# A causal mask moved from TensorE's sums to GpSimd's affine select, in a kernel of four layers on 8 cores

### Which function is being tuned?

```python
x = x + attn_a(layernorm(x))     # x: 4 x 1024 x 256; 32 query heads of 8, 8 key/value heads
x = x + ffn(layernorm(x))
x = x + attn_b(layernorm(x))
x = x + ffn(layernorm(x))

# attn_a, per key/value head: three softmaxes over the same queries, joined by gates
c_out = softmax(q @ ck.T) @ cv                 # compressed keys, one for each 16 tokens
f_out = softmax(rq @ rk[own + 8 selected blocks of 16].T) @ v   # "fine", causal inside the own block
s_out = softmax(rq @ rk[window of 64 and the 64 before].T) @ v
out   = g0 * c_out + g1 * f_out + g2 * s_out
```

### What does the change do?

The triangle is no longer added on PE. After ACT's exponential, POOL sets the entries above the diagonal of the same buffer to zero with one `affine_select` for each masked bank, 12 banks in each unit (4 `h` with 512 elements in each partition, 8 `f` with 256), and PE's product with the values waits for this. The banks of a query tile that need it come first among its fine banks. POOL's order of work becomes a plan of its own, with its output steps 15 or 18 banks after the last bank of a tile. Some positions of the other plans move by a bank. In the head of the kernel the last two of the four writes of split queries (`write_queries`) are issued after the loads of unit 1, and the load of unit 0 in the place where they were.

```diff
+def write_queries(sp, S, A, i, parts):
+    f, n = Q_ORDER[i]
+    sp.dma_start(S["qd"][:, f * P:f * P + P, GRP * n:GRP * n + GRP].rearrange("s p t -> p s t"),
+                 parts).then_inc(A["s_qd"][f], 16)
...
                 load_compressed(sp, I, S, A, 0)
-                write_queries(2)
 
                 sp.wait_ge(dve.sem, dve.at(0, "cklo"))
                 for row, part in enumerate(K_PARTS):
                     sp.dma_start(A["Kc"][DA * row:DA * row + DA], cks[:, part]).then_inc(A["s_cmp"], 16)
-                write_queries(3)
+
+                sp.wait_ge(A["s_kd"], 32)
+                load_unit(sp, I, S, A, 0)
...
-           + [("f", 2 * kt + gp) for kt in range(2 * T + 1) for gp in range(2)] + [("h", 2 * T + 1)]]
+           + [("h", 2 * T + 1)] + [("f", 2 * kt + gp) for kt in (2 * T, *range(2 * T)) for gp in range(2)]]
...
-        local, fine = mine[:3], mine[3:]
-        out += [local] + [fine[i:i + 4] for i in range(0, len(fine), 4)]
+        local, diagonal, fine = mine[:3], mine[3:6], mine[6:]
+        out += [local, diagonal] + [fine[i:i + 4] for i in range(0, len(fine), 4)]
...
+MASKED = [k for k, b in enumerate(A_BANKS) if b[1] == "h" or (b[1] == "f" and b[2] // 2 == 2 * b[0])]
...
-TURN_AT, TURN_APART, AHEAD, AHEAD_FIRST = 18, 7, 9, 5
+TURN_AT, TURN_APART, AHEAD, AHEAD_FIRST = 18, 7, 10, 5
...
-LOCAL_AT = [k for k in VALUES_AT if k >= NBANK - AHEAD][:QT // 2]
+LOCAL_AT = sorted(VALUES_AT)[-(QT // 2):]
...
+def pool_plan():
+    maxima = [e for e in A_PLAN if not e[1].startswith("turn") and e[1] != "O"]
+    plan = []
+    for n, (at, tag, u, _) in enumerate(maxima):
+        if tag == "imp":
+            plan.append(((maxima[n + len(SEL_PACE)][0] + 3 if u > 1 else -1), "select", u, 0))
+    plan += [(NBANK * u + k + 1, "mask", u, k) for u in range(UA) for k in MASKED]
+    plan += [(NBANK * u + LAST_BANK[T] + OUT_AFTER[T], "O", u, T) for u in range(UA) for T in range(4)]
+    return sorted(plan, key=lambda e: e[0])
+
+OUT_AFTER = (18, 15, 15, 15)
...
-                sp.wait_ge(A["s_kd"], 32)
-                load_f(0)
                 load_c(1)
...
                 load_f(1)
                 load_c(2)
+                for i in range(2, 4):
+                    write_queries(sp, S, A, i, G["late"][:, i - 2])
                 fine_and_window_max(0)
...
-                        if kt == 2 * T:
-                            o = out.rearrange("p (g q) -> p g q", g=2)[:, :, 0:P]
-                            last = nc.tensor.matmul(o, identb[:], caus_k[:].unsqueeze(1).broadcast_to([P, 2, P]),
-                                                    start=False, stop=True, skip_group_check=True)
...
-                        last = nc.tensor.matmul(out.rearrange("p (g q) -> p g q", g=GA), identb[:],
-                                                caus_k[:].unsqueeze(1).broadcast_to([P, GA, P]), start=False, stop=True,
...
-                    te.wait_ge(s_p, NBANK * u + k + 1)
+                    if k in MASKED:
+                        te.wait_ge(s_mk, len(MASKED) * u + MASKED.index(k) + 1)
+                    else:
+                        te.wait_ge(s_p, NBANK * u + k + 1)
...
+                def mask(u, k):
+                    po.wait_ge(s_p, NBANK * u + k + 1)
+                    g = GA if A_BANKS[k][1] == "h" else 2
+                    part = probs[:, k % NP, :].rearrange("p (g q) -> p g q", g=g)[:, :, 0:P]
+                    nc.gpsimd.affine_select(out=part, in_=part, pattern=[[0, g], [1, P]], compare_op=ALU.is_ge, fill=0.0,
+                                            base=0, channel_multiplier=-1).then_inc(s_mk, 1)
+
-                for tag, u, i in A_RING:
-                    if tag == "imp":
+                for at, tag, u, i in POOL_PLAN:
+                    if tag == "select":
                         select(u)
...
+                    elif tag == "mask":
+                        mask(u, i)
+                    else:
                         output(u, i)
```

More of the change, by code:

```diff
@@ L115, in sparse_buffers @@
         "caus_q": m.sb("A_causal_q", [P, P], BF16),
-        "caus_k": m.sb("A_causal_k", [P, P], BF16),
         "ownb": m.sb("A_own_bias", [P, QT, NBLK]),
@@ L332, in _ @@
                 bf = lambda name: I[name].bitcast(BF16)
-                for name, src in (("identb", bf("identb")), ("caus_q", bf("causal_q")), ("caus_k", bf("causal_k")),
+                for name, src in (("identb", bf("identb")), ("caus_q", bf("causal_q")),
                                   ("ownb", I["own_bias"])):
@@ L343, in _ @@
                                  ksplit[:, n]).then_inc(s_kd, 16)
-                def write_queries(i):
-                    f, n = Q_ORDER[i]
+                for i in range(2):
                     sp.wait_ge(pool.sem, pool.at(0, f"rl{i}"))
[L349 to L352, removed]
+                    write_queries(sp, S, A, i, parts(i))
                 sp.wait_ge(A["s_qd"][0], 32)
-                sp.wait_ge(A["s_c"], 16 * (5 + UNIT_ROWS))
+                sp.wait_ge(A["s_c"], 16 * (4 + UNIT_ROWS))
                 sp.wait_ge(A["s_clear"], 2)
                 load_compressed(sp, I, S, A, 0)
-                write_queries(2)
                 sp.wait_ge(dve.sem, dve.at(0, "cklo"))
@@ L760, in stream_plan @@
     return sorted(plan, key=lambda e: e[0])
+def pool_plan():
[8 more added lines that the diff above has]
+OUT_AFTER = (18, 15, 15, 15)
 A_PLAN = stream_plan()
+POOL_PLAN = pool_plan()
 A_RING = [e[1:] for e in A_PLAN if not e[1].startswith("turn")]
@@ L781, in attention_a @@
         Q, Qc, K = ([U[name] for U in units] for name in ("Q", "Qc", "K"))
-        Kc, Vc, identb, caus_q, caus_k, ownb = (A[name] for name in ("Kc", "Vc", "identb", "caus_q", "caus_k", "ownb"))
+        Kc, Vc, identb, caus_q, ownb = (A[name] for name in ("Kc", "Vc", "identb", "caus_q", "ownb"))
         Vf = [m.sb(f"Vf{p}", [P, QT, VW]) for p in range(NBUF)]
@@ L824, in attention_a @@
         s_p = sems("a_probs_ready")
+        s_mk = sems("a_probs_masked")
         s_pv = sems("a_probs_used")
@@ L1046, in scores @@
                                                 start=True, stop=True, skip_group_check=True)
-                        if kt == 2 * T:
-                            o = out.rearrange("p (g q) -> p g q", g=2)[:, :, 0:P]
-                            last = nc.tensor.matmul(o, identb[:], caus_k[:].unsqueeze(1).broadcast_to([P, 2, P]),
-                                                    start=False, stop=True, skip_group_check=True)
-                    else:
-                        nc.tensor.matmul(out, K[p][:, 0, PAD + P * i:PAD + P * i + P],
-                                         Q[p][:, 0, :, P * i:P * i + P], start=True, stop=True, skip_group_check=True)
-                        last = nc.tensor.matmul(out.rearrange("p (g q) -> p g q", g=GA), identb[:],
-                                                caus_k[:].unsqueeze(1).broadcast_to([P, GA, P]), start=False, stop=True,
+                    else:
+                        last = nc.tensor.matmul(out, K[p][:, 0, PAD + P * i:PAD + P * i + P],
+                                                Q[p][:, 0, :, P * i:P * i + P], start=True, stop=True,
                                                 skip_group_check=True)
@@ L1089, in values @@
                     last.then_inc(s_pv, 2 if kind == "f" else 1)
-                te.wait_ge(A["s_c"], 16 * (5 + UNIT_ROWS))
+                te.wait_ge(A["s_c"], 16 * (4 + UNIT_ROWS))
                 te.wait_ge(A["s_cmp"], 16 * 6)
@@ L1132, in copy_rows @@
                     nc.scalar.copy(dst[R_BLK:P], src[R_BLK:P]).then_inc(s_cp[p], 1)
-                sc.wait_ge(A["s_c"], 16 * (5 + UNIT_ROWS))
+                sc.wait_ge(A["s_c"], 16 * (4 + UNIT_ROWS))
                 copy_rows(1, "Qc")
@@ L1400, in _ @@
                             po.wait_ge(s_v, 2)
-                    elif tag == "O":
+                    elif tag == "mask":
+                        mask(u, i)
+                    else:
                         output(u, i)
@@ L2414, in constants @@
     c["causal_q"] = bits(np.where(k > q, NEG, 0.0))
-    c["causal_k"] = bits(np.where(q > k, NEG, 0.0))
     t, j, n = np.arange(QT)[None, :, None], np.arange(NBLK)[None, None, :], np.arange(N)
```

### What does the profiler show before the change?

One profiled execution on the slowest core, in us unless ns is written; L12 is line 12 of the kernel. 1 busy time (PEld: TensorE's weight loads), 2 busy tenths in 40 slices (PEclk: granted clock), 3 DMA queues, 4 the chain that ended last, 5 costly groups with the idle time before them and its releaser, 6 DMA issues. The chain is left out here.

```text
span 765.2 us, 19931 instructions; the slowest of 8 cores (763.0 to 765.2 us)
## 1 busy us (share of the span) xinstructions
PE 633.5 (83%) x6504; PEld 354.0 (46%) x6504; DVE 499.7 (65%) x1148; ACT 392.2 (51%) x718; POOL 93.8 (12%) x211
## 2 busy tenths in 40 slices
PE   2962567999999999999999988689475799998667
PEld 2521423545455454545545443478333445443156
DVE  3585399878888888888875843164546877771042
ACT  1346241666666666666676678332240266666521
POOL 3271200100302111030201112002000000000000
PEclk9985568999999999999999999799788799999979
DMA  8666453522213533331410000260023104000000
GB/s 191 151 166 117 87 68 61 73 54 42 61 27 51 121 53 83 63 63 26 61 30 5 2 3 2 71 136 1 0 58 74 42 1 96 1 3 1 1 0 28
DMA packets 29342, 41.59 MB, mean 54 GB/s; under 512 B 11192, under 2 KB 21784, under 8 KB 27576
## 3 DMA queue, kind: packets, MB, share of 16 engines
q1 hardware_dynamic: 29180, 40.28, 26.0%
q0 software_dynamic: 64, 0.03, 0.1%
HBM read 29.83 MB, written 5.77 MB: 47 GB/s over the span
## 5 line engine op out<-in xcount | busy, mean ns | idle before, releaser
L1141 ACT ACTIVATE A_probs<-A_psum 128x512 f32<-128x512 f32 x384 | 218.9, 601 | 115.4 <-PE A_psum L1044 61.9
L1225 DVE TENSOR_REDUCE A_max<-A_psum 128x1 f32<-128x512 f32 (+3 forms) x304 | 186.6, 651 | 34.6 <-PE A_psum L970 17.0
L965 PE MATMUL A_psum<-K,Q 128*128 128x512 bf16 (+3 forms) x384 | 113.0, 336 | 10.3 <-DVE A_max L1225 8.2
L2287 DVE TENSOR_REDUCE B_max<-B_psum 128x1 f32<-128x512 f32 x128 | 81.0, 684 | 22.7 <-PE B_psum L2135 21.9
L2269 ACT ACTIVATE B_probs<-B_psum 128x512 f32<-128x512 f32 x128 | 71.9, 596 | 44.1 <-PE B_psum L2135 43.4
L1044 PE MATMUL A_psum<-Q,K 128*128 128x512 bf16 x256 | 92.6, 381 | 2.0 <-ACT A_probs L1141 1.9
L1084 PE MATMUL A_psum<-A_probs,Vf 128*32 128x256 f32 x1024 | 71.6, 386 | 0.0
L965 PEld LDWEIGHTS A_psum<-K,Q 128*128 128x128 bf16 x384 | 34.7, 98 | 65.0 <-issue 49.6
L1221 DVE TENSOR_REDUCE A_max<-A_psum 128x4 f32<-128x512 f32 x64 | 41.2, 685 | 25.6 <-PE A_psum L955 25.6
L2135 PE MATMUL B_psum<-B_Kb,B_Q 128*128 128x512 bf16 (+3 forms) x128 | 45.0, 352 | 10.3 <-PEq L1785 6.2
L2135 PE MATMUL B_psum<-B_Q,B_Kb 128*128 128x512 bf16 (+3 forms) x128 | 42.5, 339 | 5.7 <-ACT B_probs L2269 5.1
(11 more groups left out here) (287 smaller groups left out, 1090.0 us busy)
## 6 DMA issues: line engine op xcount, KB each, us to landing
Q<-qd SPq DMA_DIRECT2D x48, 128.0 KB
Q<-A_biasT SPq DMA_DIRECT2D x8, 512.0 KB, 4.4
Qc<-qd SPq DMA_DIRECT2D x48, 64.0 KB
B_Dk<-in_b_dk SPq DMA_DIRECT2D x8, 384.0 KB
K<-kd SPq DMA_DIRECT2D x48, 48.0 KB
qd<-p_split SPq DMA_DIRECT2D x2, 768.0 KB, 3.8
qd<-w_late SPq DMA_DIRECT2D x2, 768.0 KB, 5.5
B_Q<-qbd SPq DMA_DIRECT2D x24, 64.0 KB, 2.2
```

The lines of the kernel that those rows point to most:

```text
L965: last = nc.tensor.matmul(o[:, g, :], Q[p][:, 0, g0 + g, P * t:P * t + P], K[p][:, 0, PAD + lo:PAD + lo + n], start=(g == 0), stop=True, s ...
L1141: nc.scalar.activation(probs[:, k % NP, :], psum[:, SCORE_BANK + k % SCORES, :], ACT.Exp, scale=SCALE_A).then_inc(s_p, 1)
L1225: op = nc.vector.reduce_max(dst, src[:, 0:ng * n].rearrange("p (g k) -> p g k", g=ng), AX)
L2287: nc.vector.reduce_max(mx[:, kh, g, qt:qt + 1], src, AX).then_inc(s_rf, 1)
```

### How long did it take before?

| | |
|---|---|
| time, median of 3 runs | 769.2 us (766.72 to 771.98) |
| time of the profiled execution | 766.72 us |
| its span, slowest core (all cores) | 765.2 us (763.0 to 765.2) |
| PE busy | 633.5 us, 83% |
| DVE busy | 499.7 us, 65% |
| ACT busy | 392.2 us, 51% |
| POOL busy | 93.8 us, 12% |
| first attention, with its banks of scores | about 133 to 480 us of the span |

### What was predicted before the run?

The prediction took PE's instruction stream to bound the banks. From 769.2 us it took 10.6 (13.6 of streaming less 3 for late masks) and 4 for the head, giving 754.6; it predicted 754.5 us, range 745 to 764.

### Faster or slower?

Faster: a run takes 1.3% less time than it did.

The kernel after takes 759.58 us (median of 4 runs, 759.01 to 761.79). Against the kernel before on the same chips the ratio is 0.9872, with a 95% interval of 0.9844 to 0.9900: 1.3% faster, or by this ratio 9.8 us of 769.2. The direction is as forecast, and the time lies in the stated range, but the gain is two thirds of the 14.6 us that were summed up.

The account below looks back on a forecast made before the run.

Parts of the forecast that it names:

- PE's stream sets the pace, so what leaves PE leaves the time: In the banks: PE's instruction stream sets the pace, so removing 96 matmuls saves their streaming, 13.6 us.
- Selects fit in behind the exponentials: In the banks: 96 POOL selects of 0.6 or 1.0 us are covered by about 2.7 us; 3 us off for late masks.
- The feared loss: In the diagonal banks: slow selects or late POOL make PE wait 20 us in all, 774 us; slower by over 1%: 0.06.
- The head: Before the banks: unit 0's key load, issued ahead of a 768 KB write, comes 5 us earlier; 4 us of gain counted.
- The sum: Whole kernel: 769.2 less 10.6 us in the banks and 4 us in the head gives 754.6 us.

### Why the prediction came true in direction and range, and where it was off

**PE's stream sets the pace, so what leaves PE leaves the time.** This step of the forecast failed in size. The forecast counted 96 triangles as 13.6 us and let 10.6 remain. Leaving the triangles out of the kernel before, with nothing in their place, brought 7.4 us over the eight units. The main cause is that DVE paces part of each unit: PE may write one of three PSUM banks again only when DVE has taken the maxima from it, and with the triangles gone DVE is busy 8.17 of 8.49 us in the second of a unit's four query tiles (banks 6 to 15). When DVE's fine maxima were cut to every second key, with PE's work unchanged, a middle unit fell from 44.42 to 43.06 us, and the removal of the triangles became worth 1.26 us a unit instead of 0.88, of 1.7 streamed. So the fine maxima had hidden 0.38 us of the 0.82. Of the rest, 0.28 us is the size of a wait for DVE's window maxima in the first tile, read in one timeline, and 0.2 us is a wait for ACT's copy of output columns in the second, which is 0.45 us without triangles and 0.24 with them. In the last unit, which has no maxima woven in and where DVE is busy 8.6 of 32.2 us, only 0.37 us of 1.7 came with the old order and positions; what hid the rest there stays open.

The forecast read this from one row for the whole stretch: PE 331.9 of 346.0 us, DVE 267.0. Both parts of that row mislead where they are taken as a measure of the pace. A mean of 77% for DVE holds stretches of 89 to 92% (7.53 of 8.49 us in banks 6 to 15 and 6.43 of 6.97 in banks 0 to 5 of the kernel before). And PE's 96% has waits in it: a matmul of 512 columns is drawn 0.38 us long though the next follows in 0.215, so a wait of up to 0.16 us leaves no gap. In banks 0 to 5 of the kernel before, PE is busy 6.95 of 6.97 us, and yet leaving out 0.43 us of triangles shortened that stretch by 0.22. The Trainium skill, "Perfetto Trace Analysis", section "Summary: the profiler window per engine type", says that TensorE's reported end is an estimate. The traces here agree, with those 0.38 and 0.215 us.

**Selects fit in behind the exponentials.** Right, and better than forecast. A select lies between the exponential and the product three banks later, and 3 us were taken off for late ones; with the selects left out a middle unit takes the same 44.42 us, and only the last unit gains, 0.35 us. They take 0.41 and 0.68 us instead of 0.6 and 1.0. The feared loss, 774 us with POOL standing behind outputs that DVE delivers late, did not occur. The 0.35 us came in another way: one select of 512 elements took 1.97 us instead of 0.63 while DVE worked on two tiles of SBUF.

**Order, groups and positions.** The forecast gave these no price. With the triangles on PE and no selects, the new order of banks, groups and positions (the plan) alone takes 1.4 us more over the eight units than the old: nothing in middle units (45.30 us in both), 1.4 us more in the last, 0.6 more in the first, and 0.7 less in the sixth. Together with the 0.35 us of the selects this replaces the 3 us taken off for POOL, so the error of the sum lies in the first step: 7.4 - 1.4 - 0.35 = 5.65 us, where 10.6 were forecast and 4.9 measured. Of the 0.75 us between the last two, 0.5 is the last unit, whose median was lengthened by late transfers (33.63 us instead of 33.11).

**The head.** Right: unit 0's keys were expected 5 us earlier, and their first use came 4.5 us earlier (84.1 to 79.6). 4 us of gain were counted, and putting the old order of writes and loads back moved the first exponential from 126.3 to 130.3 us. Against the kernel before, at 129.4, it is 3.1.

**The sum.** 4.9 us of banks (349.5 - 344.6) and 3.1 to 4.0 of head are 8.0 to 8.9 us. The timed difference is 9.8 us, with an interval of 7.7 to 12.0. That it lies nearer the forecast of 14.6 than these parts do is within the scatter.

### What carries over to other kernels?

Before counting the work taken off a busy engine as gain, cut the stage into the pieces that its plan has and look in each piece at the second engine: where it is near its limit and frees the first one's few buffers, only part of the removal comes through. A gap-free PE row is no proof that PE sets the pace, as its drawn ends cover short waits; removing the work alone, with nothing in its place, was the most direct test here. The mask on an idle engine between exponential and product was free in the middle units, where the product comes three banks later and the select takes 0.41 to 0.63 us; it cost 0.35 us where one select ran beside a DVE instruction on two tiles of SBUF.

### What was not expected of the hardware?

Four of the eight cores in the trace after had a longer last unit (34.1 to 35.8 us against 33.1), from a transfer that landed late. The last unit's maxima go to rows of Q in four small transfers. On core 1 of the kernel after (timeline, then the DMA queues in the window from 434 to 440.3 us):

```profile
434.45 2.37 SPq L905 DMA_DIRECT2D Q<-A_maxT  x4
...
440.21 0.71 PE L1061 MATMUL A_psum<-Q,K 128*128 128x256 bf16 x4 [1.79 <-DMA Q<-A_maxT]
```

```profile
q1 hardware_dynamic: 192, 0.03, 2.7%
q8 instruction: 1, 0.02, 1.3%
```

On this core the last of the four landed 5.5 us after the first was issued. On four cores of this trace it was 5.1 to 5.5 us, on the other four 3.6 to 3.7, and on all cores of the kernel before 3.6 to 3.7. On core 1 and on another late core, one packet of 16 KB of the instruction queue, of 1.1 to 1.3 us, starts when the third of the four has landed or is about to and the fourth is under way; on two cores that were in time it starts after they had landed; on core 1 of the kernel before there is none in that window. An instruction fetch in the way of small transfers fits all five, but it wasn't tested by a kernel. In the traces without selects and with the old head six more cores were late by 1.4 to 1.9 us, and each has such a packet too; but on other cores it started 0.2 to 0.5 us after the third had landed, with the fourth under way, and the fourth was in time. So the packet alone doesn't decide it. The Trainium skill, "Runtime: NRT & Kernel Launch", section "Instruction fetch mechanics", says that each engine's instructions are refilled in blocks of 16 KiB by a DMA queue of its own, and the packet's size agrees. The late landing cost the slowest core 1.8 us in which PE was idle, and TensorE's granted clock then stood at 0.50, which is 1.2 GHz, from 440.6 to 444.0 us; its last unit was 2.7 us longer than on the cores in time.

The regularity was also unexpected: with the granted clock at 1.00, the third unit of the kernel before takes 45.30 us on all eight cores within 0.01 us, where the times of whole executions scatter by some us. A changed kernel could be read to 0.1 us a unit from one trace, if several units were compared, as single ones were longer by up to 0.7 us (the fourth without selects).
